# A decoder's windowed self-attention: the mask product repeated ahead of the scores of every pair of heads

**Profiler page.** The page is one execution under the profiler, slowest core; times in us unless marked ns, Lnnn a source line. Parts: engine busy times, 40 slices in busy tenths (PEclk is TensorE's granted clock), DMA queues, the critical chain, the costliest instruction groups (busy, mean ns, idle before and its releaser), DMA issues.

```text
span 1485.7 us, 21812 instructions
## 1 busy us (share of the span) xinstructions
PE 1219.8 (82%) x7026; PEld 817.0 (55%) x7032; DVE 882.4 (59%) x2197; ACT 561.7 (38%) x1460; POOL 527.8 (36%) x616
## 2 busy tenths in 40 slices
PE   7688888999869869877789999999899905889881
PEld 3555554566734356544467346643566804777770
DVE  1678786643597974644454876668766362444443
ACT  2247776774441102444410136621566131222220
POOL 2244763642242322333320014410344163444444
PEclk9899999999869979788897999999999956999996
DMA  7275994000001001100020000000400352544444
GB/s 280 72 228 162 307 311 129 1 1 1 29 1 42 1 1 71 57 1 1 1 94 28 1 0 1 1 1 0 198 1 1 144 224 70 87 83 82 83 80 103
DMA packets 69613, 110.73 MB, mean 75 GB/s; under 512 B 5056, under 2 KB 59840, under 8 KB 66240
## 3 DMA queue, kind: packets, MB, share of 16 engines
q1 hardware_dynamic: 58896, 96.62, 19.2%
q0 software_dynamic: 10608, 12.72, 5.6%
HBM read 57.41 MB, written 51.91 MB: 74 GB/s over the span
## 4 chain that ended last, share of the span: by engine, by line
PE 65%; DVE 16%; issue 8%; ACT 5%; POOL 3%; DMA 3%; SPq 0%; POOLq 0%; DVEq 0%; ACTq 0%
PE ps L700 8%; PE ps L689 7%; PE ps L978 6%; PE ps L709 4%; PE ps L681 3%; PE ps L1032 3%; PE ps L1029 3%; PE ps L682 3%; ACT mem L1656 2%; PE ps L959 2%; PE ps L649 2%; PE ps L811 2%; PE ps L899 2%; PE ps L873 2%; PE ps L1048 1%
## 5 line engine op out<-in xcount | busy, mean ns | idle before, releaser
L1836 POOL TENSOR_SCALAR mem<-mem 128x512 f32<-128x512 f32 x256 | 178.6, 699 | 411.2 <-DVE mem L1171 408.2
L1166 DVE TENSOR_REDUCE mem<-ps 128x1 f32<-128x512 f32 x256 | 176.3, 689 | 132.0 <-PE ps L682 123.7
L1648 ACT ACTIVATE mem<-ps,mem 128x512 f32<-128x512 f32 x256 | 177.3, 693 | 122.9 <-DVE mem L1166 121.2
L689 PE MATMUL ps<-mem 128*128 128x128 f32 x1024 | 157.3, 277 | 34.1 <-ACT mem L1656 30.2
L689 PEld LDWEIGHTS ps<-mem 128*128 128x128 f32 x1024 | 120.6, 141 | 94.2 <-POOL mem L1836 66.8
L1892 POOL DMA_INDIRECT sums<-mem x63 | 97.1, 1541 | 127.5 <-DVE mem L1524 112.6
L681 PE MATMUL ps<-rounded_at 128*128 128x512 f32 x256 | 125.0, 488 | 11.5 <-DVE rounded_at L1155 10.4
L700 PE MATMUL ps<-mem 128*64 128x256 f32 x1024 | 125.1, 386 | 2.4 <-ACT mem L1656 2.4
L1656 ACT ACTIVATE mem<-ps 128x512 f32<-128x512 f32 x192 | 114.4, 597 | 6.2 <-PE ps L689 5.9
L1846 POOL TENSOR_TENSOR mem<-mem 128x512 f32<-128x512 f32 x40 | 55.4, 1385 | 139.3 <-DVE mem L1207 139.2
L682 PE MATMUL ps<-rounded_at 128*128 128x512 f32 x256 | 103.3, 404 | 0.0
(11 more groups left out here) (255 smaller groups left out, 2475.7 us busy)
## 6 DMA issues: line engine op xcount, KB each, us to landing
slots<-mem SPq DMA_DIRECT2D x15, 2312.0 KB, 9.7
mem<-in_f_w_dram SPq DMA_DIRECT2D x16, 1024.0 KB, 9.7
mem<-slots SPq DMA_DIRECT2D x63, 136.0 KB, 2.5
mem<-in_f_w_dram SPq DMA_DIRECT2D x24, 256.0 KB, 3.1
mem<-in_x_wq_dram SPq DMA_DIRECT2D x2, 2048.0 KB, 13.5
mem<-in_x_wo_dram SPq DMA_DIRECT2D x2, 2048.0 KB, 8.5
mem<-sums SPq DMA_DIRECT2D x8, 256.0 KB, 4.4
mem<-in_x_wqr_dram SPq DMA_DIRECT2D x1, 1536.0 KB, 6.4
```

Source lines behind the costliest of these rows:

```text
L689: mm = pe.transpose(ps[3 + j % 2][:, k * P:(k + 1) * P], PR[j % 6][:, k * P:(k + 1) * P], ident)
L1166: dve.tensor_reduce(nmax[:, i % 8:i % 8 + 1], ps[SB[lay][i % len(SB[lay])]][:, :], AX.X, ALU.max, negate=True)\
L1648: act.activation(PR[i % 6], ps[SB[lay][i % len(SB[lay])]][:, :], ACT.Exp, bias=nmax[:, i % 8:i % 8 + 1], accum_out=esum[:, i % 8:i % 8 + 1 ...
L1836: pool.tensor_scalar(PR[i % 6], PR[i % 6], rinv[:, i % 8:i % 8 + 1], 1.0, ALU.mult, ALU.mult)\
```

**Timings so far.**

- median of 3 runs: 1486.47 us (1484.9 to 1493.03)
- profiled execution: time, span: 1487.53 us, 1485.7 us
- TensorE busy: 1219.8 us (82%)
- VectorE busy: 882.4 us (59%)
- ScalarE busy: 561.7 us (38%)
- GpSimd busy: 527.8 us (36%)
- mean granted clock of TensorE: 0.913
- TensorE share of the chain that ended last: 65%
- the loop over the 24 pairs: from about 615.7 to 754.8 us of the span

**Task.**

```python
def _L1_attn_ref(hidden_states, w_qkv, q_norm_w, k_norm_w, w_o):
    ...
    q = _rope(q)
    k = _rope(k)
    mask = (q_idx >= k_idx) & (q_idx - k_idx <= WINDOW - 1)
    scale = 1.0 / np.sqrt(HD)
    scores = jnp.einsum('bhqd,bhkd->bhqk', q, k) * scale
    scores = jnp.where(mask[None, None], scores, -jnp.inf)
    probs = jax.nn.softmax(scores, axis=-1)
    out = jnp.einsum('bhqk,bhkd->bhqd', probs, v)
    out = out.transpose(0, 2, 1, 3).reshape(B, S, H)
    return out @ w_o.T
```

**Patch.**

`KEEP_FIRST` and `KEEP` give how many more times the mask product is written into the bank of the first half of a pair before the two that were there: 12 times in pairs 0 to 2, twice in pairs 3 to 23. Each starts the bank anew (`start=True`), so the values in it stay those of one mask product. That makes 78 more products of 128x512 in bf16, beside 48.

```diff
         U1 = 12 * B
         PAIRS1 = U1 // 2
+        KEEP_FIRST, KEEP = 12, 2
...
                         if m >= 2:
                             pe.wait_ge(a1_ex, 2 * m - 2)
                         mask = maskb[:, 0:P] if kind == 0 else maskb[:, P:3 * P]
-                        for hh in range(2):
+                        for hh in [0] * (KEEP_FIRST if m < 3 else KEEP) + [0, 1]:
                             pe.matmul(ps[2 * (m % 2) + hh], identb, mask.unsqueeze(1).to_broadcast([P, g, 512 // g]), start=True, stop=False,
                                       skip_group_check=True)
```

**Estimate beforehand.** It took the 139 us loop over 24 pairs, where VectorE and TensorE wait for each other in turn, as the place of the change: products plus 16 us, clock minus 11, plus 5: 1491 us, 8 in 10 within 1482 to 1504.

**Effect.** The edit hardly moved the run time (+0.33%).

| | before | after |
|---|---|---|
| median of 42 runs | 1489.76 us | 1492.78 us |
| lowest to highest | 1480.83 to 1512.77 us | 1482.55 to 1499.61 us |
| ratio to before | | 1.0033, 95% interval 1.002 to 1.0047 |
| profiled execution, span | 1485.7 us | 1491.9 us |
| mean granted clock, whole span | 0.913 | 0.926 |

Twelve of the 42 runs of before lie between 1507 and 1513 us and are left out of the ratio; the changed kernel has no such run, and over all 42 runs each the means are 1494.2 and 1492.8 us.

The account below looks back on a forecast made before the run.

Parts of the forecast that it names:

- 16 - 11 = 5: Loop over the 24 pairs: added products cost 16 us, returning clock gives back 11 us, so plus 5 us.
- The products are on the path: Loop over 24 pairs: mask products stand ahead of the scores, so TensorE's time in the 78 added ones lengthens the period.
- 0.27 us for a product: Mask products ahead of the scores: 0.27 us each at the full clock, so 11.3 us for the 42 later ones.
- 5 us net for the 36 products of the first three pairs: Pairs 0 to 2: the 36 added products cost net 5 us after what they give back.
- a cost of 11.7 us and 7 back: Pairs 0 to 2: 9.7 us plus some 2 at half clock; 7 back from a filled wait and earlier full clock.
- 11 of 14 us of clock come back: Loop over the 24 pairs: some clock drops stay away, returning 11 us of perhaps 14 lost to the lower clock.
- My rows gave 10 us to win: Loop's 53 us at 1.2 GHz: 1.35 of each 7.02 us turn could come back, 10 us in all.

**Why the prediction was right, and which terms of it were not.**

The kernel got slower by 0.33% (1.0033, interval 1.002 to 1.0047), about 4.9 us. I had forecast 1491 us, 5 more than the 1486.47 then known; the median was 1492.78. That the numbers are so near is in part luck: in the loop of the two profiles cost less return was 13.4 - 11.3 = 2.1 us, where I had 16 - 11 = 5; a price too high by nearly 3 us stood in for time outside the loop that my sum did not have.

**Main cause.** The 78 added mask products stand ahead of the scores, on the path on which TensorE and VectorE wait for each other, so their time adds to the kernel's: 4.4 us net in the first three pairs (16.46 us against 12.03), where they also fill a wait and bring the full clock earlier, and 9.0 us (42 x 0.215) in the other 21. The clock they keep gives back about 11.3 us: from pair 3 on it is 0.96 in place of 0.84, and the stretch takes 124.8 us against 127.0 + 9.0. In the two profiles the loop is thus 2.1 us longer (141.2 against 139.1). The other 4 us between those profiles lie outside it: 2.9 in the next stage, 1.9 behind that, less 0.7 ahead of the loop. The times of many runs point to the first three pairs, though the intervals overlap: with the 42 later products alone the ratio was 1.0002 (0.9973 to 1.0032) in place of 1.0033.

**The products are on the path: right.** With four in place of two in each later pair, the kernel took 1501.21 us (ratio 1.009), and a turn of the loop 5.83 us against 5.40 with two and 4.97 with none.

**0.27 us for a product: too much.** It was read from two products and the start of the scores behind them; that distance, 0.54 us, also holds the change from one kind of product to the next. With four products it is 0.97 us, so added ones cost 0.43 us for two, 0.215 each, 9.0 us for 42 and not 11.3. The Trainium skill, "TensorE: Matmul & The Clock Gate", section "Wait — 56ns, not 53.3ns?", gives 215.7 ns from start to start at 512 columns and the full clock; the trace agrees, with 0.215 us.

**5 us net for the 36 products of the first three pairs: right in sum, not in its terms.** It was 4.4 us, in the change and with these products alone, where the first stretch took 16.44 us; with the later ones alone it took 12.02, as before. I had reckoned a cost of 11.7 us and 7 back. In the timeline the twelve added ahead of the scores take 5.0, 2.2 and 2.2 us more in pairs 0, 1 and 2, 9.3 in all, and 4.9 came back: both terms were too large, and the errors cancelled.

**11 of 14 us of clock come back: right in size.** My rows gave 10 us to win; that it was 14, and that 11 of them would return, were guesses. With products only in TensorE's waits and none ahead of the scores, the stretch from pair 3 on ran at 1.00 and took 112.7 us. So the kernel before lost 127.0 - 112.7 = 14.3 us there to the lower clock, and the change regained 11.3 of it. The 3 us left go with the short drops behind gaps of 1.98 us, which the added products do not fill.

**What the prediction did not have: the bare loop has no fixed clock.** The lower clock slows TensorE's part of a turn, and a whole run of turns can stay there. With only the 36 products of the first three pairs the kernel took 1507.82 us (ratio 1.0129): the loop started at the full clock and still fell to a mean of 0.57 from 693 us to its end, 143.2 us from pair 3 on where before took 127.0 with the same instructions. For 31.6 us of that the clock was 0.50 without a break. With four in place of twelve in each of the first three pairs, and none later, the profile had 129.1 us. What decides between them is open; so is whether early products bring the long fall about, or only make more frequent what the bare loop also does by itself, since each kernel has one trace. With products in nearly every turn the clock of that stretch was 0.93, 0.95, 0.96 and 1.00 in four kernels. The Trainium skill, "TensorE: Matmul & The Clock Gate", section "What's actually happening", says of the chip's watch over TensorE that it runs free and does not restart with the kernel; that fits such a spread, but no run here shows the watch itself.

**The 2.9 us in the next stage do not go with the denser loop.** The folding of the weights took 61.6 us after the change and 58.7 before; with four products in every later pair, the densest path of all, it took 58.4, with the later ones alone 58.4, with products in the waits 58.5. First the stage with four per pair. Then the changed kernel where its clock fell behind a gap of 1.43 us, for some 3 us; the trace before has the same gap there, took 3.83 us for the last line's 5.29, and kept the full clock to 782 us.

```profile
766.19:824.60 58.41, 55.49 (x322) 45.09 (x321) 29.68 (x64) 3.07 (x8) 5.92 (x16) 0.85 0.20 77
```

```profile
773.23 0.44 PE L463 MATMUL ps<-mem 128*128 128x128 f32 x2 [1.43 <-DVE mem L1096]
774.14 0.61 PE L463 MATMUL ps<-mem 128*128 128x128 f32 x2 [0.47 <-DVE mem L1096]
774.67 5.29 PE L635 MATMUL ps<-mem 128*64 128x256 f32 x32
```

So somewhat under half of the measured 4.9 us is explained by the loop of the two profiles; the rest was not pinned to a stage over many runs.

**What to carry to other kernels.**

Work added to keep TensorE's clock belongs in its waits, not ahead of what the next engine waits for: on the path 78 products cost 13 us net to regain 11, and in the gaps 94 cost none and regained 14, for a kernel 1.3% faster. Price the most that the clock can give back (here 14.3 us in a stretch of 127) before adding anything, and price an added product by the turn's length with and without it, not by its distance to another kind. A start at the full clock alone holds nothing: here each turn with a gap of 1.98 us could lose it again.

**What the runs showed of the hardware that I had not expected.**

TensorE at its full clock fell to 1.2 GHz behind single waits of 1.98 us in a loop in which it was busy for 96 of 127 us, and the same instructions ran at a mean clock between 0.70 and 0.84 from one kernel to the next. Once fallen, the clock could stay at 1.2 GHz for 31.6 us with no wait above 1.07 us, while in the same trace it had held 2.4 GHz for 33.6 us with waits of up to 1.98. Cutting that wait to 0.69 us and nearly all others from 1.25 to 0.39, with work of no use, held 2.4 GHz over 112.7 us.
